# Group averages by shuffles on VectorE, the eviction at the head of its slot, and a new order of ScalarE's slot

## The chip, the cores and the metric

The kernel runs on one core of one Trainium2 chip. The metric is the device time of one execution in microseconds (us). Of the engines, TensorE (PE) multiplies, VectorE (DVE) and ScalarE (ACT) work on whole tiles, GpSimd (POOL) and SyncE (SP) only start transfers once the first image is in.

## What is computed

A group normalisation with 32 groups of 4 channels, a 2:4 sparsification of the activations and of the weights, a 3x3 convolution with bias, and the input added to the result:

```python
def _gn(v, G=32, eps=1e-5):
    g = v.reshape(B_, G, C_ // G, H_, W_)
    m = jnp.mean(g, axis=(2, 3, 4), keepdims=True)
    s = jnp.var(g, axis=(2, 3, 4), keepdims=True)
    return ((g - m) / jnp.sqrt(s + eps)).reshape(v.shape)

def nm_sparsify_last(t, m=4, n=2):      # keeps the 2 largest of each 4
    a = jnp.abs(t.reshape(-1, m))
    thr = jax.lax.top_k(a, n)[0][:, n - 1:n]
    return jnp.where((a >= thr) & (a != 0.0), t.reshape(-1, m), 0.0).reshape(t.shape)

# xs, ws: x and weight sparsified along the channels
out = conv(xs, ws, 3x3, padding 1) + bias_p[None, :, None, None]
x = x + out        # with _gn(x) as the convolution's input
```

x is 16 images of 128 channels by 112 x 112 pixels in float32. Channels lie on the 128 partitions, so a group is four neighbouring partitions.

## The kernel before

Each image is cut into 7 chunks of 16 rows (1792 pixels), so there are 112 chunks, and one **slot** of every engine's program belongs to one chunk t. The five engines have programs of their own, written out by hand, and semaphores between them: an engine runs its program strictly in the order written. In slot t:

- PE multiplies chunk t in two halves q = 0, 1. A half is 43 matmuls: `first_step` (6 corrections into the even bank, then 9 taps into the odd bank), `second_step` (12), `last_step` (6 corrections, 9 taps and one `inject`, L985, which adds the crossed term of the even bank to the odd one and signals `quad_done`). The order in a slot is second_step(t, 0), first_step(t, 1), last_step(t, 0), second_step(t, 1), first_step(t+1, 0), last_step(t, 1). Products are made of row sums and differences (`v16`, written by VectorE's `combine`) and of the two halves of the input in float16 (`x16`).
- VectorE does `cross` for each half (L710, needed by the inject), the 2:4 mask of chunk t+4 (`compare`: L647 to L655, `threshold`: L666, L668), the masked and centred input of chunk t+3 (`sparse`, L674), its low half (`low`, L680), `combine` of chunk t+2 (L689 to L692) and the eviction of the even rows of chunk t (`residual`, L721). Before those last two it waits for PE's slot t to be complete.
- ScalarE takes two snapshots of a bank for each half (`keep_m1`, L397, which second_step waits for, and `keep_both`, L405, which last_step waits for), evicts the odd rows (`evacuate_odd`, L417), writes seeds for the next use of the bank (`seed`, L432), adds the bias (L423), and does three or four long operations of 1792 elements: two sums for the next images' statistics (`add_up`, L443), `high` (L388) for chunk t+3 and `absolute` (L380) for chunk t+5, which takes the group mean off. For the first chunk of an image `absolute` waits for `negmean_kept` (L379), since it needs that image's mean.
- SP waits for the mask of a chunk, moves it between partition layouts by four transfers, and then loads a later chunk in the other layout (`xb`) by four. POOL stores a finished chunk and loads the chunk two images on into the same place.

Statistics of the next image are finished once in an image b, in three slots s: in slot `means_at(b) - 1` VectorE makes channel tuples and aggregates them (`finish_tuples`, `channel_stats`, `keep_shift`); in slot `means_at(b)` = 2 (3 for the first image) PE multiplies the channel means by a 128x128 averaging matrix `avg_c` in float32 (L914), VectorE copies the mean and its negative out of the bank (`keep_means`, L611, L612), PE averages the variances (L919) and VectorE adds EPS (`keep_var`, L621); in slot `use_at(b)`, the next one, ScalarE takes the root (L392) and VectorE makes the scale (`keep_scale`, L626 to L633). The first slots, 0 and 1, are written out by hand with `combine` in halves; the loop over slots begins with `HEAD` = 2.

Of the kernel before, what the change touches and what calls it, by code (L numbers as in the profile page):

```python
# [7 lines left out]
ALU = mybir.AluOpType  # L8
# [52 lines left out]
def conv_kernel(nc, x, weight, bias, ident, inject, avg_chan, out):  # L61
# [6 lines left out]
    with ExitStack() as ctx:  # L68
# [27 lines left out]
        avg_c = sb("avg_c", [P, P], F32)  # L96
# [20 lines left out]

        def stat_cell(b_set, n):

            return banks[:, b_set, 0, TPIX + n:TPIX + n + 1]  # L120

# [64 lines left out]
        group_mean = sem("group_mean")  # L186
# [4 lines left out]
        group_var = sem("group_var")  # L191
# [73 lines left out]

        def pix(k):
            return slice(k * CPIX, (k + 1) * CPIX)
# [5 lines left out]
        def _(sp):  # L273
# [17 lines left out]
            sp.dma_start(avg_c[:, :], avg_chan).then_inc(consts_in, 16)  # L291
# [74 lines left out]
        def _(act):  # L366
# [141 lines left out]
            def slot(i, b, p, s, t):  # L508
# [5 lines left out]
                keep_both(t, p, s, 0)  # L514
                if t == HEAD:
                    second_sum(4, True)
# [8 lines left out]
                for fi, fp, fk, before in sums_now[0:1]:  # L525
                    add_up(fi, fp, fk, False, before)
                evacuate_odd(t, p, s, 0)
                if exists(t + 2):
                    ni, nq, nk = ahead(i, p, s, 2)
                    seed(t + 2, nq, nk, 0)  # L530
                    add_bias(t + 2, ni, nq, nk)
                late = b == 0 and s == 3
# [11 lines left out]
                for fi, fp, fk, before in sums_now[0:1]:  # L544
                    add_up(fi, fp, fk, True, before + 1)
                for fi, fp, fk, before in sums_now[1:]:
                    add_up(fi, fp, fk, False, before)
                    add_up(fi, fp, fk, True, before + 1)
# [8 lines left out]
        def _(dve):  # L557
# [50 lines left out]
            def keep_means(n, p, b_set):  # L608

                dve.wait_ge(group_mean, n + 1)  # L610
                V.tensor_copy(params[:, p, 0:1], stat_cell(b_set, 0)).then_inc(mean_kept, 1)  # L611
                V.tensor_scalar(params[:, p, 1:2], stat_cell(b_set, 0), -1.0, None, ALU.mult).then_inc(negmean_kept, 1)  # L612
# [70 lines left out]
            def combine(c, i, p, k, lows):  # L683


                dve.wait_ge(lo_done, lows)
                ring = (p * CHUNKS + k) % 2
                d0, d1, d2, d3 = (x16[:, :, k * CROWS + n:k * CROWS + n + CROWS - 1:2, :] for n in range(4))
                V.tensor_tensor(v16[:, ring, 0], d0, d2, ALU.subtract)  # L689
                V.tensor_tensor(v16[:, ring, 1], d1, d2, ALU.add)  # L690
                V.tensor_tensor(v16[:, ring, 2], d2, d1, ALU.subtract)
                V.tensor_tensor(v16[:, ring, 3], d3, d1, ALU.subtract).then_inc(v_done, QUADS)  # L692
# [19 lines left out]
            def residual(t, k, p):  # L712
# [90 lines left out]
            keep_means(0, 0, SETS - 1)  # L803
# [3 lines left out]
            keep_var(0, SETS - 1)  # L807
# [41 lines left out]
            residual(1, 1, 0)  # L849
# [6 lines left out]
            def late_slot(i, b, p, s, t):  # L856
                cross(t, 0)
                sparse(t + 3, *ahead(i, p, s, 3))
                keep_means(b + 1, 1 - p, bank_set(p, s, -1))
                low(t + 3, *ahead(i, p, s, 3))  # L860
                compare(t + 4, *ahead(i, p, s, 4))
                cross(t, 1)
                threshold(t + 4, *ahead(i, p, s, 4))
                keep_var(b + 1, bank_set(p, s, -1))
                dve.wait_ge(quad_done, QUADS * (t + 1))
                combine(t + 2, *ahead(i, p, s, 2), t + 4)
                residual(t, s, p)

            def slot(i, b, p, s, t):
                if b == 0 and s == means_at(b):  # L870
                    late_slot(i, b, p, s, t)
                    return
                more = exists(t + CHUNKS)
                cross(t, 0)
                if exists(t + 4):
                    compare(t + 4, *ahead(i, p, s, 4))
                if s == means_at(b) and more:
                    keep_means(b + 1, 1 - p, bank_set(p, s, -1))
                if s == use_at(b) and more:
                    keep_scale(b + 1, 1 - p)  # L880
                if exists(t + 3):
                    sparse(t + 3, *ahead(i, p, s, 3))
                if exists(t + 4):
                    threshold(t + 4, *ahead(i, p, s, 4))
# [3 lines left out]
                if exists(t + 3):  # L888
                    low(t + 3, *ahead(i, p, s, 3))
# [3 lines left out]
                if s == means_at(b) and more:  # L893
                    keep_var(b + 1, bank_set(p, s, -1))
                if exists(t + 2):

                    dve.wait_ge(quad_done, QUADS * (t + 1))
                    combine(t + 2, *ahead(i, p, s, 2), t + 4 if exists(t + 3) else t + 3)
                if s == means_at(b) - 1 and more:
# [5 lines left out]
                else:  # L905
                    residual(t, s, p)
# [4 lines left out]
        def _(pe):  # L911
            def mean_products(n, b_set):
                pe.wait_ge(chan_stats, n + 1)
                nc.tensor.matmul(stat_cell(b_set, 0), avg_c[:, :], cstat[:, 0:1], start=True,  # L914
                                 stop=True).then_inc(group_mean, 1)

            def var_product(n, b_set):
                pe.wait_ge(chan_var, n + 1)
                nc.tensor.matmul(stat_cell(b_set, 1), avg_c[:, :], small[:, 1:2], start=True,  # L919
                                 stop=True).then_inc(group_var, 1)  # L920

# [66 lines left out]
            pe.wait_ge(consts_in, 48)  # L988
            mean_products(0, SETS - 1)
            var_product(0, SETS - 1)  # L990
# [12 lines left out]
            pe.wait_ge(var_eps, 1)  # L1003

            first_step(0, 0, 0, 0)

            def slot(i, b, p, s, t):
                more = exists(t + CHUNKS)
                second_step(t, p, s, 0)
                if s == use_at(b) and more:  # L1010

                    pe.wait_ge(negmean_kept, b + 2)
                    pe.wait_ge(var_eps, b + 2)
                first_step(t, p, s, 1)
                last_step(t, p, s, 0)
                if s == means_at(b) and more:

                    pe.wait_ge(even_done, t + 2)
                    mean_products(b + 1, bank_set(p, s, -1))
# [5 lines left out]
                if s == means_at(b) and more:  # L1025

                    var_product(b + 1, bank_set(p, s, -1))
# [28 lines left out]
```

## Time and profile before

| | us |
|---|---|
| median of 3 runs | 1907.03 (1906.21 to 1907.13) |
| time of the profiled execution | 1906.77 |
| its span, first to last instruction | 1905.0 |
| PE busy | 1842.2 (97%) |
| DVE busy | 1791.7 (94%) |
| ACT busy | 1393.7 (73%) |
| POOL busy | 123.0 (6%) |

A duration in a row is that of one instruction; neighbours on an engine overlap a little, so the distance from one start to the next is shorter than the duration. The chain of work that ended last is PE for 94% of the span.

### The profile page before, as it was taken

The numbers are of one execution on the slowest core, as the hardware profiler recorded it, in microseconds if no ns is written. First come the engines' busy times: TensorE is split into PE (matmuls) and PEld (weight loads), VectorE is DVE, ScalarE is ACT, GpSimd is POOL, SyncE is SP. The second block draws the span as 40 slices with busy tenths as digits, with TensorE's granted clock in tenths as the row PEclk, the third lists the DMA queues.
The fourth block names the chain that finished last, engine by engine and source line by source line (L and its number), as shares of the span: only waits on it lengthen the run. The fifth ranks groups of instructions, "written<-read, shape, count | busy, mean of one in ns | idle before, by whom it ended". The sixth has DMA issues, their size and how long they took to land.

```text
span 1905.0 us, 25503 instructions
## 1 busy us (share of the span) xinstructions
PE 1842.2 (97%) x9727; PEld 952.7 (50%) x9727; DVE 1791.7 (94%) x1993; ACT 1393.7 (73%) x1689; POOL 123.0 (6%) x242
## 2 busy tenths in 40 slices
PE   1979999999999999999999999999999999999999
PEld 0435455555555555555555555555555555555554
DVE  8999999999999999999999999999999999999982
ACT  6877777777778777777777778777777777775542
POOL 1000000000000000000000000000000000000000
PEclk9989999999999999999999999999999999999999
DMA  7545555555555545555555555555555555553311
GB/s 274 189 151 200 173 190 188 169 189 179 189 179 186 190 170 190 183 187 187 174 189 173 191 184 182 191 172 190 178 187 186 181 189 169 189 170 125 131 74 78
DMA packets 162202, 336.40 MB, mean 177 GB/s; under 512 B 75744, under 2 KB 133216, under 8 KB 162080
## 3 DMA queue, kind: packets, MB, share of 16 engines
q0 software_dynamic: 32192, 205.08, 29.2%
q1 hardware_dynamic: 129888, 129.69, 22.6%
q8 instruction: 77, 1.26, 0.3%
q14 instruction: 45, 0.37, 0.1%
HBM read 206.24 MB, written 102.76 MB: 162 GB/s over the span
## 4 chain that ended last, share of the span: by engine, by line
PE 94%; DVE 2%; ACT 1%; issue 1%; DMA 1%; SPq 0%; POOL 0%; ACTq 0%; DVEq 0%; POOLq 0%
PE banks L928 91%; PE banks L985 2%; DMA xs<-x 1%; ACT junk L443 0%; DVE x L680 0%; ACT x L388 0%; DMA xb<-x 0%; SPq L277 0%; ACT xb L380 0%; DVE v L703 0%; DVE v L704 0%; DVE tmp L647 0%; DVE tmp L648 0%; DVE v L705 0%; POOL xs L322 0%
## 5 line engine op out<-in xcount | busy, mean ns | idle before, releaser
L928 PE MATMUL banks<-x,w_hi 128*128 128x444 f16 (+3 forms) x4032 | 834.5, 352 | 0.0
L928 PE MATMUL banks<-v,w_sum 128*128 128x444 f16 (+1 forms) x2688 | 585.0, 354 | 12.9 <-issue 10.2
L928 PEld LDWEIGHTS banks<-x,w_hi 128*128 128x128 f16 x4032 | 395.4, 98 | 367.7 <-issue 2.7
L443 ACT ACTIVATE junk<-xs,shift 128x1792 f16<-128x1792 f32 x216 | 384.2, 1779 | 43.5 <-DVE shift L565 35.6
L928 PEld LDWEIGHTS banks<-v,w_sum 128*128 128x128 f16 x2688 | 263.7, 99 | 256.2 <-issue 14.3
L417 ACT ACTIVATE xs<-banks,w_pow 128x448 f32<-128x448 f32 x224 | 139.9, 625 | 269.9 <-PE banks L985 269.8
L928 PE MATMUL banks<-v,w_lo 128*128 128x444 f16 (+1 forms) x1344 | 328.3, 353 | 2.8 <-ACT m L405 2.8
L928 PE MATMUL banks<-v,w_hi 128*128 128x444 f16 (+1 forms) x1344 | 328.6, 354 | 0.0
L680 DVE SCALAR_TENSOR_TENSOR x<-z,params,x 128x1792 f16<-128x1792 f32 x112 | 233.2, 2082 | 19.7 <-ACT x L388 19.5
L674 DVE SCALAR_TENSOR_TENSOR z<-xs,params,mask_c 128x1792 f32<-128x1792 f32 x112 | 232.8, 2078 | 0.0
L668 DVE TENSOR_TENSOR mask_b<-xb,tmp 128x1792 uint8<-128x1792 f32 x111 | 224.8, 2025 | 3.8
L397 ACT ACTIVATE m<-banks 128x448 f16<-128x448 f32 x224 | 121.4, 542 | 144.5 <-PE banks L928 144.5
L388 ACT ACTIVATE x<-z,params 128x1792 f16<-128x1792 f32 x112 | 199.8, 1784 | 32.2 <-DVE z L674 32.0
L380 ACT ACTIVATE xb<-xb,params 128x1792 f32<-128x1792 f32 x111 | 197.1, 1776 | 3.9 <-DVE params L612 3.3
L928 PEld LDWEIGHTS banks<-v,w_lo 128*128 128x128 f16 x1344 | 131.6, 98 | 126.2 <-ACT m L405 3.7
L928 PEld LDWEIGHTS banks<-v,w_hi 128*128 128x128 f16 x1344 | 131.8, 98 | 123.4 <-issue 0.7
L432 ACT ACTIVATE banks<-xs,seed_bias,w_pow 128x448 f32<-128x448 f32 x224 | 163.0, 728 | 7.3
L354 POOL DMA_DIRECT2D out<-xs x111 | 59.6, 537 | 1327.7 <-DVE xs L721 1317.0
L689 DVE TENSOR_TENSOR v<-x 128x1792 f16<-128x1792 f16 x108 | 118.0, 1092 | 25.5 <-PE banks L985 20.3
L721 DVE SCALAR_TENSOR_TENSOR xs<-banks,w_pow,xs 128x896 f32<-128x896 f32 x111 | 127.1, 1145 | 6.0 <-PE banks L985 6.0
L647 DVE TENSOR_TENSOR tmp<-xb 128x896 f32<-128x896 f32 x111 | 120.4, 1085 | 0.1
L648 DVE TENSOR_TENSOR tmp<-xb 128x896 f32<-128x896 f32 x111 | 120.4, 1085 | 0.0
(90 smaller groups left out, 1224.8 us busy)
## 6 DMA issues: line engine op xcount, KB each, us to landing
xs<-x POOLq DMA_DIRECT2D x112, 896.0 KB, 4.8
xb<-x SPq DMA_DIRECT2D x444, 224.0 KB, 3.3
out<-xs POOLq DMA_DIRECT2D x111, 896.0 KB, 3.8
mask_c<-mask_b SPq DMA_DIRECT2D x448, 56.0 KB, 1.9
xs<-x SPq DMA_DIRECT2D x4, 224.0 KB, 4.0
v<-weight SPq DMA_DIRECT2D x1, 576.0 KB, 3.6
out<-xs POOLq DMA_DIRECT2D x1, 448.0 KB, 2.8
out<-xs SPq DMA_DIRECT2D x1, 448.0 KB, 2.5
```

The costliest lines, as they stand in the source:

```text
L380: nc.scalar.activation(blk, blk, ACT.Abs, bias=params[:, p, 1:2], scale=1.0).then_inc(abs_done, 1)
L388: nc.scalar.activation(rows(0, k), z[:, :], ACT.Copy, scale=params[:, p, 2:3]).then_inc(hi_done, 1)
L397: nc.scalar.activation(m16[:, q, :], banks[:, bank_set(p, s, q), 0, 0:TPIX], ACT.Copy, scale=2 * MSCALE).then_inc(m1_kept, 1)
L417: nc.scalar.activation(rows_of(p, s, 1)[:, q * QP:(q + 1) * QP, :], odd_bank(p, s, q), ACT.Copy, scale=w_pow[:, 3:4]).then_inc(odd_done, 1)
L432: nc.scalar.activation(odd_bank(p, s, q), rows_of(p, s, 1)[:, q * QP:(q + 1) * QP, :], ACT.Identity, bias=seed_bias[:, 0:1], scale=w_pow[: ...
L443: nc.scalar.activation(junk[:, :], xs[:, p, pix(k)], ACT.Square if square else ACT.Identity, bias=shift[:, 0:1], scale=1.0, accum_out=sums ...
L647: V.tensor_tensor(tmp[:, 0:2, :], blk[:, 0:2, :], blk[:, 2:4, :], ALU.min).then_inc(pair_min, 1)
L668: V.tensor_tensor(mask_b[:, :, :], blk, tmp[:, 1:2, :].to_broadcast([P, BLOCK, QPIX]), ALU.is_ge).then_inc(mask_done, 1)
L674: V.scalar_tensor_tensor(out=z[:, :], in0=xs[:, p, pix(k)], scalar=params[:, p, 0:1], in1=mask_c[:, :], op0=ALU.subtract, op1=ALU.mult).th ...
L680: V.scalar_tensor_tensor(out=rows(1, k), in0=z[:, :], scalar=params[:, p, 2:3], in1=rows(0, k), op0=ALU.mult, op1=ALU.subtract).then_inc(l ...
L721: V.scalar_tensor_tensor(out=rows_e, in0=e_banks, scalar=w_pow[:, 3:4], in1=rows_e, op0=ALU.mult, op1=ALU.add).then_inc(even_done, 1)
L928: return nc.tensor.matmul(dst[:, :, u:v], w, src[:, :, u + dx:v + dx], start=start, stop=stop, skip_group_check=True)
```

## The change

Four things are done. The averages over a group's four partitions are made on VectorE: `group_sum` shuffles a 128x1 column with its neighbour (lane xor 1), adds, shuffles with lane xor 2 and adds again; every one of these four operations waits for the one ahead of it (`group_step`). The products L914 and L919, their matrix and PE's waits for the statistics are gone. VectorE's slot t now begins with `residual(t - 1)`, followed by `combine` of chunk t+1 in two pairs with `cross(t, 0)` between them, where the slot before ended with `combine(t + 2)` and `residual(t)`; `cross(t, 1)` stands in front of `threshold`. `keep_var` moves to the slot after `keep_means`. ScalarE's slot evicts the second odd half of the chunk before, `absolute` and the bias stand ahead of the first odd eviction, and `high` ahead of `keep_m1`.

In the built program of the change each of the 64 shuffles is preceded by an instruction of its own that loads the lane selection; the wait of the shuffle stands on it.

```diff
@@ ScalarE, slot
                 keep_both(t, p, s, 0)
+                if t > HEAD:
+                    evacuate_odd(t - 1, *before(p, s), 1)
+                    if exists(t + 1):
+                        ni, nq, nk = ahead(i, p, s, 1)
+                        seed(t + 1, nq, nk, 1)
...
+                if exists(t + 2):
+                    add_bias(t + 2, *ahead(i, p, s, 2))
+                late = b == 0 and s == 3
+                if exists(t + 5) and t != 2 and not late:
+                    absolute(t + 5, *ahead(i, p, s, 5))
                 evacuate_odd(t, p, s, 0)
...
                 keep_both(t, p, s, 1)
+                if exists(t + 3) and not late:
+                    high(t + 3, *ahead(i, p, s, 3))
                 if exists(t + 1):
                     ni, nq, nk = ahead(i, p, s, 1)
                     keep_m1(t + 1, nq, nk, 0)
-                if exists(t + 3) and not late:
-                    high(t + 3, *ahead(i, p, s, 3))
-                if exists(t + 5) and t != 2:
+                if late:
                     absolute(t + 5, *ahead(i, p, s, 5))
...
-                evacuate_odd(t, p, s, 1)
-                if exists(t + 2):
-                    ni, nq, nk = ahead(i, p, s, 2)
-                    seed(t + 2, nq, nk, 1)
+                if t == LAST:
+                    evacuate_odd(t, p, s, 1)
@@ VectorE
+            def group_sum(col):
+
+                for n, turned_by in enumerate((1, 2)):
+                    src = col if n == 0 else turn[:, 1:2]
+                    group_step_done(V.stream_shuffle(turn[:, 0:1], src, [lane ^ turned_by for lane in range(32)]))
+                    group_step_done(V.tensor_tensor(turn[:, n + 1:n + 2], src, turn[:, 0:1], ALU.add))
+
+            def keep_means(n, p):
+
+                dve.wait_ge(chan_stats, n + 1)
+                group_sum(cstat[:, 0:1])
+                V.tensor_scalar(params[:, p, 0:1], turn[:, 2:3], 1.0 / BLOCK, None, ALU.mult).then_inc(mean_kept, 1)
+                V.tensor_scalar(params[:, p, 1:2], turn[:, 2:3], -1.0 / BLOCK, None, ALU.mult).then_inc(negmean_kept, 1)
...
-            def keep_var(n, b_set):
-                dve.wait_ge(group_var, n + 1)
-                V.tensor_scalar(small[:, 2:3], stat_cell(b_set, 1), EPS, None, ALU.add).then_inc(var_eps, 1)
+            def keep_var(n):
+                dve.wait_ge(chan_var, n + 1)
+                group_sum(small[:, 1:2])
+                V.tensor_scalar(small[:, 2:3], turn[:, 2:3], 1.0 / BLOCK, EPS, ALU.mult, ALU.add).then_inc(var_eps, 1)
@@ VectorE, slot
+                if t > HEAD:
+                    residual(t - 1, *before(p, s))
+                if s == use_at(b) and more:
+                    keep_var(b + 1)
+                if t > HEAD and exists(t + 1):
+                    combine_inner(t + 1, *ahead(i, p, s, 1), t + 3 if exists(t + 2) else t + 2)
                 cross(t, 0)
+                if t > HEAD and exists(t + 1):
+                    combine_outer(t + 1, *ahead(i, p, s, 1))
@@ PE
-                if s == means_at(b) and more:
-
-                    pe.wait_ge(even_done, t + 2)
-                    mean_products(b + 1, bank_set(p, s, -1))
                 second_step(t, p, s, 1)
...
-                if s == means_at(b) and more:
-
-                    var_product(b + 1, bank_set(p, s, -1))
```

The order on ScalarE, in the slot of the second image in which the third image's mean is made. Before, from the bias onwards (L423; L405 and L397 are the snapshots keep_both and keep_m1, L388 is high, L380 absolute, L443 a sum, L417 the odd eviction, L432 a seed):

```order
L423 ACTIVATE xs<-xs,bias_s 128x8x112 [waits z_done]
L405 ACTIVATE m<-banks 128x448 [waits crossed,both_done]
L397 ACTIVATE m<-banks 128x448 [waits m1_done]
L388 ACTIVATE x<-z,params 128x1792 [waits z_done]
L380 ACTIVATE xb<-xb,params 128x1792 [waits negmean_kept,xb_loaded1]
L443 ACTIVATE junk,sums<-xs,shift 128x1792 [waits summed]
L417 ACTIVATE xs<-banks,w_pow 128x4x112 [waits quad_done]
L432 ACTIVATE banks<-xs,seed_bias,w_pow 128x448 [waits odd_done]
```

After, from the same bias onwards (L421 the bias, L378 absolute, L415 the odd eviction, L430 the seed, L403 keep_both, L386 high, L395 keep_m1, L441 a sum):

```order
L421 ACTIVATE xs<-xs,bias_s 128x8x112 [waits z_done]
L378 ACTIVATE xb<-xb,params 128x1792 [waits negmean_kept,xb_loaded1]
L415 ACTIVATE xs<-banks,w_pow 128x4x112 [waits quad_done]
L430 ACTIVATE banks<-xs,seed_bias,w_pow 128x448 [waits odd_done]
L403 ACTIVATE m<-banks 128x448 [waits crossed,both_done]
L386 ACTIVATE x<-z,params 128x1792 [waits z_done]
L395 ACTIVATE m<-banks 128x448 [waits m1_done]
L441 ACTIVATE junk,sums<-xs,shift 128x1792 [waits summed]
```

The operation that waits for the negative mean has moved from behind both snapshots to ahead of both, and `high` from behind keep_m1 to ahead of it.

On VectorE in the same slot, before, from the eviction that ends the slot ahead to the masking of chunk t+3 (L721 residual, L710 cross, L647 to L655 compare, L611 to L616 keep_means, L674 sparse):

```order
L721 SCALAR_TENSOR_TENSOR xs<-banks,w_pow,xs 128x8x112 [waits biased,quad_done]
L710 TENSOR_TENSOR m<-m 128x448 [waits both_kept]
L647 TENSOR_TENSOR tmp<-xb 128x896 [waits mask_done,abs_done]
L648 TENSOR_TENSOR tmp<-xb 128x896
L653 TENSOR_TENSOR tmp<-tmp 128x448 [waits pair_min]
L655 TENSOR_TENSOR tmp<-tmp 128x448 [waits pair_max]
L611 COPY params<-banks 128x1 [waits group_mean]
L612 TENSOR_SCALAR params<-banks 128x1
L614 TENSOR_TENSOR small<-cstat,params 128x1 [waits mean_kept]
L616 SCALAR_TENSOR_TENSOR small<-small,cstat 128x1 [waits mean_off]
L674 SCALAR_TENSOR_TENSOR z<-xs,params,mask_c 128x1792 [waits mask_moved]
```

After, from the slot's start to the negative mean (L750 residual, L714 to L721 combine, L739 cross, L667 to L675 compare, L623 and L624 the group sum, L631 the negative mean):

```order
L750 SCALAR_TENSOR_TENSOR xs<-banks,w_pow,xs 128x8x112 [waits biased,quad_done]
L714 TENSOR_TENSOR v<-x 128x1792 [waits quad_done,lo_done]
...
L739 TENSOR_TENSOR m<-m 128x448 [waits both_kept]
...
L675 TENSOR_TENSOR tmp<-tmp 128x448 [waits pair_max]
L623 STREAM_SHUFFLE turn<-cstat 128x1 [waits chan_stats]
L624 TENSOR_TENSOR turn<-cstat,turn 128x1 [waits group_step]
L623 STREAM_SHUFFLE turn<-turn 128x1 [waits group_step]
L624 TENSOR_TENSOR turn<-turn 128x1 [waits group_step]
L630 TENSOR_SCALAR params<-turn 128x1 [waits group_step]
L631 TENSOR_SCALAR params<-turn 128x1
```

The four operations of `combine` now stand between the eviction and `compare`, and four chained operations ahead of the negative mean.

## Rows read from the trace of the kernel before

**Rows 1.** Waits of PE: who waited for whom, us in total, times, longest

```profile
PE banks L985 <- DVE m L710: 9.6, 2, 9.2
PE banks L928 <- ACT m L405: 2.8, 2, 1.9
```

**Rows 2.** Timeline of PE, then DVE, a slot with products: start, us, instruction

```profile
228.89 0.36 PE L985 MATMUL banks<-m,inject_s 128*128 128x448 f16 x1
229.09 0.28 PE L914 MATMUL banks<-cstat,avg_c 128*128 128x1 f32 x2
229.23 1.30 PE L928 MATMUL banks<-v,w_sum 128*128 128x448 f16 x6
...
237.58 0.28 PE L919 MATMUL banks<-small,avg_c 128*128 128x1 f32 x2
...
228.45 0.38 DVE L710 TENSOR_TENSOR m<-m 128x448 f16<-128x448 f16 x1
```

**Rows 3.** Timeline of PE, then DVE, an undisturbed slot near the end

```profile
1871.48 1.30 PE L928 MATMUL banks<-v,w_sum 128*128 128x448 f16 x6
...
1884.74 0.73 PE L928 MATMUL banks<-v,w_lo 128*128 128x448 f16 x3
...
1887.78 1.30 PE L928 MATMUL banks<-v,w_sum 128*128 128x448 f16 x6
...
1871.68 1.09 DVE L689 TENSOR_TENSOR v<-x 128x1792 f16<-128x1792 f16 x1 [4.93 <-PE banks L985]
```

**Rows 4.** Timeline of DVE around keep_means, keep_var and keep_scale

```profile
231.82 0.15 DVE L611 COPY params<-banks 128x1 f32<-128x1 f32 x1
231.89 0.15 DVE L612 TENSOR_SCALAR params<-banks 128x1 f32<-128x1 f32 x1
232.01 0.16 DVE L614 TENSOR_TENSOR small<-cstat,params 128x1 f32<-128x1 f32 x1
232.21 0.22 DVE L616 SCALAR_TENSOR_TENSOR small<-small,cstat 128x1 f32<-128x1 f32 x1
232.35 2.08 DVE L674 SCALAR_TENSOR_TENSOR z<-xs,params,mask_c 128x1792 f32<-128x1792 f32 x1
...
239.42 1.09 DVE L689 TENSOR_TENSOR v<-x 128x1792 f16<-128x1792 f16 x1
...
247.87 0.16 DVE L626 RECIPROCAL small<-small 128x1 f32<-128x1 f32 x1
...
248.59 2.08 DVE L674 SCALAR_TENSOR_TENSOR z<-xs,params,mask_c 128x1792 f32<-128x1792 f32 x1
```

**Rows 5.** Timeline of DVE, the slot in which the channel statistics are made

```profile
221.91 0.17 DVE L597 TENSOR_SCALAR tuple_tmp<-sums 128x7 f32<-128x7 f32 x1 [1.36 <-ACT junk L443]
...
222.53 1.09 DVE L689 TENSOR_TENSOR v<-x 128x1792 f16<-128x1792 f16 x1
...
226.54 0.24 DVE L606 BATCH_NORM_AGGREGATE cstat<-tuples 128x2 f32<-128x21 f32 x1
...
227.39 1.15 DVE L721 SCALAR_TENSOR_TENSOR xs<-banks,w_pow,xs 128x896 f32<-128x896 f32 x1
```

**Rows 6.** Timeline of ACT, a stretch without a wait inside it

```profile
236.15 1.77 ACT L380 ACTIVATE xb<-xb,params 128x1792 f32<-128x1792 f32 x1
237.83 1.77 ACT L443 ACTIVATE junk<-xs,shift 128x1792 f16<-128x1792 f32 x1
...
239.60 0.61 ACT L417 ACTIVATE xs<-banks,w_pow 128x448 f32<-128x448 f32 x1
...
240.92 0.52 ACT L405 ACTIVATE m<-banks 128x448 f16<-128x448 f32 x1
```

**Rows 7.** Timeline of SP's queue; then the page's DMA issues, last number us to landing

```profile
217.81 2.76 SPq L283 DMA_DIRECT2D mask_c<-mask_b  x4
220.61 3.04 SPq L277 DMA_DIRECT2D xb<-x  x4
...
xb<-x SPq DMA_DIRECT2D x444, 224.0 KB, 3.3
```

More of the change, by code:

```diff
@@ L47, with conv_kernel @@
 MSCALE = 2.0 ** -13
-def conv_kernel(nc, x, weight, bias, ident, inject, avg_chan, out):
+def conv_kernel(nc, x, weight, bias, ident, inject, out):
     x_chan = x.rearrange("b c h w -> b c (h w)")
@@ L264, in last_half, with before @@
             return slice((CHUNKS - 1) * CPIX + q * QROWS * W, (CHUNKS - 1) * CPIX + (q + 1) * QROWS * W)
+        def before(p, s):
+            m = CHUNKS * p + s - 1
+            return m // CHUNKS % 2, m % CHUNKS
         def pix(k):
@@ L681, in low, with transform, combine_inner, combine_outer @@
                                        op0=ALU.mult, op1=ALU.subtract).then_inc(lo_done, 1)
-            def combine(c, i, p, k, lows):
-                dve.wait_ge(lo_done, lows)
[L687 to L692, printed above, removed]
+            def transform(c, p, k):
+                ring = (p * CHUNKS + k) % 2
+                d = [x16[:, :, k * CROWS + n:k * CROWS + n + CROWS - 1:2, :] for n in range(4)]
+                return v16[:, ring], d
+            def combine_inner(c, i, p, k, lows):
+                dve.wait_ge(lo_done, lows)
+                dve.wait_ge(quad_done, QUADS * (c - 1))
+                v, (d0, d1, d2, d3) = transform(c, p, k)
+                V.tensor_tensor(v[:, 1], d1, d2, ALU.add)
+                V.tensor_tensor(v[:, 2], d2, d1, ALU.subtract)
+            def combine_outer(c, i, p, k):
+                v, (d0, d1, d2, d3) = transform(c, p, k)
+                V.tensor_tensor(v[:, 0], d0, d2, ALU.subtract)
+                V.tensor_tensor(v[:, 3], d3, d1, ALU.subtract).then_inc(v_done, QUADS)
             def combine_half(c, q):
@@ L806, in _ @@
             dve.sem_inc(w_ready, 1)
-            keep_var(0, SETS - 1)
+            keep_var(0)
             compare(0, 0, 0, 0)
@@ L854, in _, with slot @@
             combine_half(3, 1)
-            def late_slot(i, b, p, s, t):
-                cross(t, 0)
[L858 to L874, printed above, removed]
+            def slot(i, b, p, s, t):
+                more = exists(t + CHUNKS)
+                late = b == 0 and s == means_at(b)
+                if t > HEAD:
[4 more added lines that the diff above has]
+                    combine_inner(t + 1, *ahead(i, p, s, 1), t + 3 if exists(t + 2) else t + 2)
+                cross(t, 0)
+                if t > HEAD and exists(t + 1):
+                    combine_outer(t + 1, *ahead(i, p, s, 1))
+                if late:
+                    sparse(t + 3, *ahead(i, p, s, 3))
+                    keep_means(b + 1, 1 - p)
+                    low(t + 3, *ahead(i, p, s, 3))
                 if exists(t + 4):
                     compare(t + 4, *ahead(i, p, s, 4))
-                if s == means_at(b) and more:
-                    keep_means(b + 1, 1 - p, bank_set(p, s, -1))
+                if s == means_at(b) and more and not late:
+                    keep_means(b + 1, 1 - p)
                 if s == use_at(b) and more:
                     keep_scale(b + 1, 1 - p)
-                if exists(t + 3):
+                if exists(t + 3) and not late:
                     sparse(t + 3, *ahead(i, p, s, 3))
-                if exists(t + 4):
-                    threshold(t + 4, *ahead(i, p, s, 4))
                 if t == LAST:
@@ L887, in slot @@
                 cross(t, 1)
-                if exists(t + 3):
+                if exists(t + 4):
+                    threshold(t + 4, *ahead(i, p, s, 4))
+                if exists(t + 3) and not late:
                     low(t + 3, *ahead(i, p, s, 3))
@@ L892, in slot @@
                     finish_tuples(b + 1, sums_before(b + 2, 0))
-                if s == means_at(b) and more:
[L894 to L899, printed above, removed]
                     channel_stats()
@@ L911, in _ @@
         def _(pe):
[L912 to L920, printed above, removed]
             def product(dst, w, src, dx, start, stop):
```

53 lines of the change are left out of this document (18 added, 35 removed).

## The prediction

> **What bounds the kernel now.** I read the table of busy times first: PE has work for 97% of the span, VectorE for 94%, ScalarE for 73%. Two engines are close to full, so the question is who waits for whom in a slot, and that the timelines tell. An undisturbed slot of PE runs from one second_step to the next in 16.30 us (1871.48 to 1887.78) without a gap; nothing but fewer matmuls shortens it [rows 3]. What the change can win is what PE loses beside these slots. The waits of PE show 9.6 us for VectorE's cross, 9.2 of them one wait behind the first slots, and 2.8 us for a snapshot, 1.9 of them one [rows 1]; the start is VectorE's work, one operation behind the other. And once per image, in the slot with the two averaging products, a half lasts 8.35 us (229.23 to 237.58) where half of 16.30 is 8.15, and each product then takes 0.14 (229.09 to 229.23) [rows 2, 3]. The 0.20 is no cost of the product: cross ends at 228.45 + 0.38 = 228.83 and the inject starts 0.06 later [rows 2], so VectorE, at the end of its long statistics slot, is late there. The other half looks the same. So an image loses 2 x (0.20 + 0.14) = 0.68.
>
> **What the change removes.** Both products and both late crosses. VectorE's cross now comes behind one eviction and half a combine, some 3 us into the slot, where PE wants it at about 8. That saves 0.68 per image for the 14 images behind the first loop slots: 9.5 us. If that were all, the time would be 1897.
>
> **What it costs on VectorE.** A group sum is four chained operations. A small operation that waits for the one ahead starts 0.20 behind it (232.01 to 232.21); one that doesn't wait, 0.07 (231.82 to 231.89) [rows 4]. Four steps are 0.80. No shuffle is in the trace. Each is two instructions in the built program, the load of the lane selection and the shuffle. The load costs at least 0.07, what an operation that waits for nothing costs, and at most another 0.20 step [rows 4]; a shuffle quicker than the copy beside it is excluded by nothing, but 0.05 is all there is to win. I take 0.10 per shuffle, nearer the lower end since nothing waits between the two: a group sum is 1.00, between 0.70 and 1.20.
>
> The page "Vector Engine (DVE) Microarchitecture Reference" of the Trainium skill (section 3.8) says that the load has no tensor stream and that the selection stays until the next load. By it the load would sit at the 0.07 end, which takes 1.7 us off the sum. The page "VectorE: DVE Perf Modes" of the Trainium skill (section The DRAIN you can't avoid) says that a semaphore between two Vector operations costs nothing extra. By it a group sum would fall to about 0.4 and most of the stall below would go. The trace disagrees for operations this small (0.20 against 0.07) [rows 4]; rival 3 has the case.
>
> **Where these lie.** VectorE has slack: from combine to the start of keep_scale, that is combine, eviction, one cross and compare, it needs 247.87 - 239.42 = 8.45; sparse, threshold, the other cross and low are 239.42 - 232.35 = 7.07 less 0.18 for the old keep_var: 6.89 [rows 4]. A plain slot is 15.34 against PE's 16.30, so it catches up 0.96 per slot and starts a slot 0.20 behind PE's (1871.48 to 1871.68) [rows 3]. The statistics slot adds 0.62 + 0.85 = 1.47 [rows 5]; ScalarE's sum, for which VectorE waited 1.36 there before [rows 5], comes early enough now. So it enters the means slot 0.20 + 15.34 + 1.47 - 16.30 = 0.71 late. By itself that harms nobody.
>
> **The new wait.** In the means slot ScalarE's `absolute` for the new image's first chunk needs the negative mean, and it now stands ahead of an eviction, a seed and keep_both, which PE's last_step wants 13.26 into the slot (1871.48 to 1884.74) [rows 3]. Absolute takes 1.68 to the next start (236.15 to 237.83), eviction and seed 1.32 (239.60 to 240.92), keep_both 0.52 [rows 6], the hand-over 0.06 [rows 2]. So absolute must start by 13.26 - 0.06 - 0.52 - 1.32 - 1.68 = 9.68. VectorE reaches the shuffles at 0.71 + 8.45 = 9.16, spends 1.00, and the second multiplication ends 0.22 later (231.82 to 231.89 + 0.15) [rows 4]: 10.38, with the hand-over 10.44. **PE stalls 0.76.** Behind absolute wait two snapshots, the eviction and `high`; before, absolute stood behind them all and had the mean at 232.04 against its start at 236.15 [rows 4, 6].
>
> One slot on, `high` stands ahead of keep_m1, which PE wants at 16.30. cross(t, 1) waited for the late snapshot, so VectorE enters this slot at 13.99 + 4.90 - 17.06 = 1.83 (4.90 is the 6.89 above without sparse, 17.06 is PE's slot with the stall). Then 8.45, keep_var 1.07, keep_scale 0.72 (247.87 to 248.59) and sparse 2.08 [rows 4] make 14.15; high 1.68, snapshot 0.52 [rows 6] and the two hand-overs make 16.44: PE stalls 0.14 more. Together 0.90 against the 0.68 saved: **+0.22 per image, +3.1 for 14.**
>
> **The start and the first loop slots.** Up to the first matmul VectorE's chain gains two group sums, 2.00, less 0.15 in which it waited for a product: +1.85, on PE's path in full. In slot 3 the waits of 0.9 and 0.4 behind the long ones [rows 1] and 0.28 of products go; laid out again with the same durations, ScalarE still takes two long operations ahead of keep_both, and about 0.8 of waits come back: -0.8. In slot 4 VectorE is 2.25 late with the mask of chunk 7. From a mask to the last of SP's eight issues go 223.65 - 0.76 - 217.81 = 5.08 and 3.3 to landing [rows 7], so the block for `absolute` lands 10.65 into the slot, 0.97 behind the 9.68 above; before, this slot lost 0.2. +0.75. The head gives +1.8.
>
> **Sum.** 1906.77 + 3.1 + 1.8 = 1911.7; I say 1911.5. The profiled execution is 0.26 under the median of the runs, which I leave as it is. The same view of POOL and SP: a store starts some 3 us earlier than before and its successor too, nothing waits for these.
>
> **Rivals.** About 0.2% (3.8 us, so 1903.2 to 1910.8) is what a measurement of this kernel can tell from no change.
>
> 1. *Forecast:* the negative mean holds up ScalarE and costs a little more than the late crosses. 1909 to 1914, chance 0.36. Each 0.10 on a shuffle is 0.4 per image, 6 us.
> 2. *The same mechanism, cheaper:* shuffle and load cost the 0.20 of one step, or ScalarE's hand-overs are shorter. Stall near 0.6 against 0.68: 14 x -0.1 + 1.4: about 1905 to 1909, no change. 0.22.
> 3. *The stall doesn't form:* it needs the mean later than 9.68 - 0.06. VectorE would have to reach compare 0.8 earlier, which the 8.45 of a stretch without waits speaks against [rows 4], or chained small operations would have to cost 0.07, not 0.20. Then only savings and start count: 1906.8 - 9.5 + 1.8 = 1899, faster. 0.12.
> 4. *The block load is late as well (slower):* a block lands 8.4 behind its mask [rows 7]. Two slots behind the means, VectorE is 2.5 late, the mask of the slot before ends 0.5 into the slot and the block lands at 9.0, only 0.7 ahead of 9.68. The store, which started apart from these loads before, now falls into the same 5 us. If sharing costs the block 1.5 us, PE loses 0.8 more per image: 14 x 0.8 = 11: 1922. It decides from 0.7 us on; a longest landing isn't in these rows. 0.20.
> 5. *A dearer shuffle (slower):* 0.30 each instead of 0.10: 14 x 0.8 + 0.8 = 12 more: 1923. 0.10.
>
> **How the numbers follow.** Rival 1 is slower for two thirds (0.24), 4 and 5 wholly: 0.54. Same: a third of rival 1 (0.12) and rival 2 (0.22): 0.34. Faster: 0.12. The range 1903 to 1924 leaves out rival 3 and the tail of 4 and 5.
>
> **What would show it.** In the profile after: PE waits for ScalarE's keep_both some 14 times, once per image, about 0.8 each; ScalarE's absolute waits for VectorE's L631, about 3.5 us each time (from 6.8 to 10.4 in the slot); no waits of PE for cross behind the first image; an image 0.2 longer while PE's plain slots stay 16.30; first matmul 1.9 later. A start of shuffle to add of 0.30. If PE waits for keep_both in other slots too, with absolute waiting for the block, it is rival 4. If PE has no wait at all in the loop, rival 3. Wrong would also be the whole layout if VectorE didn't catch up to 0.2 by the next statistics slot.

## The result, and the profile after

| | before | after |
|---|---|---|
| median of 6 runs, us | 1906.95 | 2017.59 (2011.82 to 2020.71) |
| profiled execution, us | 1906.77 | 2019.24 |
| its span, us | 1905.0 | 2017.5 |
| PE busy, us | 1842.2 | 1866.7 |
| mean granted clock of PE | 0.996 | 0.982 |

The ratio is 1.0579 (95% interval 1.0562 to 1.0595): the changed kernel is 110 us slower. The forecast was 1911.5, range 1903 to 1924. The sign was right, the size was not: what sets off the 110 us is a late block load, to which the prediction gave a rival of its own, at a tenth of its price.

The page after: busy times, the chain that ended last by engine and by line, and the transfers (KB each, median us from issue to landing).

```profile
PE 1866.7 (93%) x9663; PEld 945.7 (47%) x9663; DVE 1807.3 (90%) x2185; ACT 1388.8 (69%) x1689; POOL 123.0 (6%) x242
...
DVE 30%; DMA 23%; SPq 17%; ACT 14%; issue 9%; PE 6%; POOL 0%; ACTq 0%; DVEq 0%; POOLq 0%
DMA xb<-x 22%; DVE mask_b L688 10%; SPq L282 10%; ACT xb L378 8%; SPq L276 8%; PE banks L931 6%; DVE tmp L686 3%; DVE x L700 3%; ACT m L403 3%; ACT xs L415 3%; DVE tmp L667 1%; DVE tmp L668 1%; DVE v L715 1%; DVE v L720 1%; DVE v L721 1%
...
xb<-x SPq DMA_DIRECT2D x444, 224.0 KB, 4.3
out<-xs POOLq DMA_DIRECT2D x111, 896.0 KB, 5.8
```

Before, PE made up 94% of the chain; now it is 6%, and the chain is shared out between VectorE, a transfer, SP's queue and ScalarE. That is the mark of a loop through several engines and a transfer. A block's loads land 4.3 us after their issue and no longer 3.3 [rows 7]; a store lands after 5.8, where the page of the kernel before has 3.8:

```profile
out<-xs POOLq DMA_DIRECT2D x111, 896.0 KB, 3.8
```

The waits after: who waited for whom, us in total, times, longest.

```profile
ACT xb L378 <- DMA xb<-x: 298.3, 88, 7.7
DVE m L739 <- ACT m L403: 158.4, 100, 4.6
...
ACT xb L378 <- DVE params L631: 88.9, 15, 7.0
PE banks L931 <- ACT m L403: 87.3, 83, 5.0
...
PE banks L988 <- DVE m L739: 9.6, 2, 9.2
```

PE waits 83 times for keep_both, where the forecast had some 14; VectorE waits 100 times for it; ScalarE waits 88 times for a block. The long wait behind the first slots is what it was [rows 1].

One turn of the loop, in the chain view of the changed kernel (start, us, what; L688 ends the mask, L282 moves it, L276 loads the block, L378 is absolute, L415 the eviction, L403 keep_both, L739 cross, L686 the threshold):

```profile
993.21 2.04 DVE mask_b L688
995.26 0.57 SPq L282
...
998.09 0.60 SPq L276
...
1000.02 6.91 DMA xb<-x
1006.95 1.79 ACT xb L378
1008.74 0.53 ACT xs L415
...
1009.96 0.53 ACT m L403
1010.51 0.04 DVE m L739
...
1010.82 0.63 DVE tmp L686
1011.47 2.04 DVE mask_b L688
1013.53 0.57 SPq L282
```

The mask of one chunk is done at 995.26, that of the next at 1013.53: 18.27 us a turn, where PE needs 16.30 for a slot [rows 3]. 11.69 of it lie between the mask and absolute, 6.58 between absolute and the next mask. This turn is one of the longer ones: the next takes 10.25 (1013.53 to 1023.78) and the same 6.6: 16.8. Over the middle of the kernel (300 to 1700 us) the 69 waiting absolutes start 10.3 us behind the first move of their mask in the median, so a median turn is 16.9.

What else ran then, in the timeline of the changed kernel, POOL and then PE:

```profile
999.14 0.54 POOL L352 DMA_DIRECT2D out<-xs  x1 [9.96 <-ACT xs L415]
...
1010.54 0.74 PE L931 MATMUL banks<-v,w_lo 128*128 128x448 f16 x3 [0.78 <-ACT m L403]
```

The store of a finished chunk starts 1.05 us behind the first of the block's four loads, 1.2 in the median over the middle of the kernel. Before, it started 5.7 behind it, when the block was about to land.

The loss is not spread evenly. Of the 112.5 us between the two profiled executions, 48.8 lie in 90 ordinary slots behind the first image, half a microsecond each, and 56.0 in the 15 slots in which a mean is made, 3.7 each; 5.6 lie in the first image's slots and 2.0 ahead of them. One slot with a mean, PE, VectorE and ScalarE of the changed kernel:

```profile
958.90 1.30 PE L931 MATMUL banks<-v,w_sum 128*128 128x448 f16 x6
...
975.31 1.24 PE L931 MATMUL banks<-v,w_lo 128*128 128x448 f16 x3 [2.99 <-ACT m L403]
...
980.04 1.30 PE L931 MATMUL banks<-v,w_sum 128*128 128x448 f16 x6
...
962.19 1.15 DVE L750 SCALAR_TENSOR_TENSOR xs<-banks,w_pow,xs 128x896 f32<-128x896 f32 x1
...
952.27 1.79 ACT L378 ACTIVATE xb<-xb,params 128x1792 f32<-128x1792 f32 x1 [3.25 <-DMA xb<-x]
971.72 1.79 ACT L378 ACTIVATE xb<-xb,params 128x1792 f32<-128x1792 f32 x1 [5.97 <-DVE params L631]
```

Here absolute waits for the mean and not for its block. It starts 19.45 us behind the one before it (952.27 to 971.72): a second loop, with no transfer in it, from absolute over keep_both and cross to VectorE, and through VectorE's whole slot with the statistics to the negative mean. Since the first loop keeps VectorE late, it has nothing caught up when it comes to this slot: it enters it 3.29 us behind PE (958.90 to 962.19). PE then waits 2.99, its matmuls behind the wait are slow, and the slot lasts 21.14 (958.90 to 980.04).

### The profile page after: what moved, and what is told of

Same layout as the page of the kernel before. It is cut to its first block, busy times and chain, and to the rows that moved or that the text cites. A ratio compares the mean times of both kernels' runs of the same rounds, so it can differ in the third digit from the quotient of the medians.

```text
span 2017.5 us, 25535 instructions
## 1 busy us (share of the span) xinstructions
PE 1866.7 (93%) x9663; PEld 945.7 (47%) x9663; DVE 1807.3 (90%) x2185; ACT 1388.8 (69%) x1689; POOL 123.0 (6%) x242
## 4 chain that ended last, share of the span: by engine, by line
DVE 30%; DMA 23%; SPq 17%; ACT 14%; issue 9%; PE 6%; POOL 0%; ACTq 0%; DVEq 0%; POOLq 0%
DMA xb<-x 22%; DVE mask_b L688 10%; SPq L282 10%; ACT xb L378 8%; SPq L276 8%; PE banks L931 6%; DVE tmp L686 3%; DVE x L700 3%; ACT m L403 3%; ACT xs L415 3%; DVE tmp L667 1%; DVE tmp L668 1%; DVE v L715 1%; DVE v L720 1%; DVE v L721 1%
## 5 line engine op out<-in xcount | busy, mean ns | idle before, releaser
L931 PE MATMUL banks<-x,w_hi 128*128 128x444 f16 (+3 forms) x4032 | 845.3, 356 | 0.0
L378 ACT ACTIVATE xb<-xb,params 128x1792 f32<-128x1792 f32 x111 | 198.4, 1788 | 387.2 <-DMA xb<-x 298.3
L931 PE MATMUL banks<-v,w_lo 128*128 128x444 f16 (+1 forms) x1344 | 333.4, 357 | 87.7 <-ACT m L403 87.3
L441 ACT ACTIVATE junk<-xs,shift 128x1792 f16<-128x1792 f32 x216 | 384.6, 1781 | 8.5 <-DMA xs<-x 7.7
L931 PEld LDWEIGHTS banks<-v,w_sum 128*128 128x128 f16 x2688 | 263.5, 98 | 263.7 <-DVE v L734 16.3
L931 PE MATMUL banks<-v,w_hi 128*128 128x444 f16 (+1 forms) x1344 | 334.8, 359 | 0.0
L931 PEld LDWEIGHTS banks<-v,w_lo 128*128 128x128 f16 x1344 | 124.9, 98 | 233.7 <-ACT m L403 126.4
L739 DVE TENSOR_TENSOR m<-m 128x448 f16<-128x448 f16 x224 | 86.7, 387 | 158.4 <-ACT m L403 158.4
L688 DVE TENSOR_TENSOR mask_b<-xb,tmp 128x1792 uint8<-128x1792 f32 x111 | 224.8, 2025 | 3.8
L386 ACT ACTIVATE x<-z,params 128x1792 f16<-128x1792 f32 x112 | 199.2, 1778 | 16.2 <-DVE z L694 15.9
L403 ACT ACTIVATE m<-banks 128x448 f16<-128x448 f32 x224 | 119.4, 533 | 124.4 <-PE banks L931 124.4
L430 ACT ACTIVATE banks<-xs,seed_bias,w_pow 128x448 f32<-128x448 f32 x224 | 162.9, 728 | 7.3
L395 ACT ACTIVATE m<-banks 128x448 f16<-128x448 f32 x224 | 119.9, 535 | 54.2 <-PE banks L931 54.2
L415 ACT ACTIVATE xs<-banks,w_pow 128x448 f32<-128x448 f32 x224 | 139.4, 622 | 24.6 <-PE banks L988 24.5
L750 DVE SCALAR_TENSOR_TENSOR xs<-banks,w_pow,xs 128x896 f32<-128x896 f32 x111 | 127.0, 1144 | 15.9 <-PE banks L988 15.6
L667 DVE TENSOR_TENSOR tmp<-xb 128x896 f32<-128x896 f32 x111 | 120.1, 1082 | 0.1
```

The source lines that it names most:

```text
L378: nc.scalar.activation(blk, blk, ACT.Abs, bias=params[:, p, 1:2], scale=1.0).then_inc(abs_done, 1)
L386: nc.scalar.activation(rows(0, k), z[:, :], ACT.Copy, scale=params[:, p, 2:3]).then_inc(hi_done, 1)
L403: nc.scalar.activation(m16[:, 2, :], banks[:, bank_set(p, s, q), 0, 0:TPIX], ACT.Copy, scale=MSCALE).then_inc(both_kept, 1)
L415: nc.scalar.activation(rows_of(p, s, 1)[:, q * QP:(q + 1) * QP, :], odd_bank(p, s, q), ACT.Copy, scale=w_pow[:, 3:4]).then_inc(odd_done, 1)
L430: nc.scalar.activation(odd_bank(p, s, q), rows_of(p, s, 1)[:, q * QP:(q + 1) * QP, :], ACT.Identity, bias=seed_bias[:, 0:1], scale=w_pow[: ...
L441: nc.scalar.activation(junk[:, :], xs[:, p, pix(k)], ACT.Square if square else ACT.Identity, bias=shift[:, 0:1], scale=1.0, accum_out=sums ...
```

## The experiments

Each is the changed kernel with one edit unless it says otherwise; a ratio is against the kernel before, on the same chip.

### Absolute back behind the snapshots

```diff
@@ ScalarE, slot
-                if exists(t + 5) and t != 2 and not late:
-                    absolute(t + 5, *ahead(i, p, s, 5))
                 evacuate_odd(t, p, s, 0)
...
-                if late:
+                if exists(t + 5) and t != 2:
                     absolute(t + 5, *ahead(i, p, s, 5))
```

> The changed kernel with one operation moved back: absolute stands behind high and keep_m1 on ScalarE, as before. Theory A (a loop closes: the mask of chunk t+4 is moved, the block of chunk t+6 is loaded behind it, absolute waits for the block, keep_both waits behind absolute, cross behind keep_both and the next mask behind cross): the loop is open, PE's slots are 16.30 us again, the time is 1906.8 - 9.5 + 1.8 = about 1899, and ScalarE hardly waits for a block. Theory B (the rest of the new order, or the shuffles and means, cost the 110 us): it stays above 1990.

1900.49 us, ratio 0.9969 (0.9956 to 0.9983). One line in another place gives 117 us back and makes the kernel 6 us faster than before. The store takes nearly as long as in the changed kernel (5.8), a load of the block a little more than before:

```profile
xb<-x SPq DMA_DIRECT2D x444, 224.0 KB, 3.6
out<-xs POOLq DMA_DIRECT2D x111, 896.0 KB, 5.6
```

Its PE waits 1.2 us for keep_both in all. That 3.6 is a median over single loads and hides that the last of a block's four is late: from the first move of the mask to that landing this kernel takes 10.2 us in the median, the changed one 10.3 and the kernel before 8.5. So neither VectorE's new slot nor the shuffles cost the 110 us, and a slow store and a late block alone cost nothing.

### The store after the block

```diff
@@ POOL, slot
                 pool.wait_ge(even_done, t + 3)
+                if t > HEAD and exists(t + 6):
+                    buf, uses = xb_use(*ahead(i, p, s, 6))
+                    pool.wait_ge(xb_loaded[buf], 64 * uses)
                 pool.dma_start(out_chan[b, :, pix(s)], xs[:, p, pix(s)]).then_inc(stored[p][s], 16)
```

> The changed kernel, but POOL stores chunk t only after the block of chunk t+6 has landed, so that the store no longer runs beside the block's load; the order on ScalarE and VectorE is untouched. Theory A with collision (a block takes 10.3 to 11.7 us from its mask because the store shares the DMA engines; undisturbed 8.4, and 8.4 + 6.6 = 15.0 is under 16.3): the loop is there but too short to bind, time about 1912, as was forecast. Theory C (the place of absolute alone suffices, the store is innocent): 2010 to 2020, unchanged.

1906.52 us, ratio 1.0002 (0.9991 to 1.0013). No order on a compute engine was touched, and 111 us are gone. The page and the waits of this kernel:

```profile
xb<-x SPq DMA_DIRECT2D x444, 224.0 KB, 3.3
out<-xs POOLq DMA_DIRECT2D x111, 896.0 KB, 3.8
```

```profile
ACT xb L381 <- DMA xb<-x: 92.8, 64, 3.8
...
PE banks L934 <- ACT m L406: 8.8, 15, 1.4
```

Both transfers land as before the change. (The load of the next x chunk, which follows a store, starts later too; the small store below tells the two apart.) ScalarE still waits for 64 blocks, which start it 8.5 us behind the mask in the median and not 10.3; PE no longer notices, as 8.5 + 6.6 = 15.1 is under 16.3. The slots with a mean are short again as well: they last 0.7 us beyond 16.30 on average, and 4.2 in the changed kernel. The collision is needed for the loss.

### Cross behind the threshold

```diff
@@ VectorE, slot
-                cross(t, 1)
+                if t == LAST:
+                    cross(t, 1)
                 if exists(t + 4):
                     threshold(t + 4, *ahead(i, p, s, 4))
+                if t < LAST:
+                    cross(t, 1)
```

> The changed kernel with VectorE's cross(t, 1) behind threshold again, so that the mask no longer waits for keep_both; absolute stays ahead of keep_both and the collision stays. Theory A: the loop is open, VectorE catches up, a block that lands 11.7 us behind its mask comes about 8.6 us into the slot, ahead of the 9.7 at which PE begins to lose: 1912 to 1925. Theory C: the block is late by itself, in or out of a loop: above 1980.

1910.60 us, ratio 1.0021 (1.0009 to 1.0032), a little under the range expected. The collision is still there: ScalarE waits for 60 blocks, 10.4 us behind the mask in the median, as in the changed kernel; over all blocks the last load lands 10.0 behind it. But the next mask no longer waits for keep_both, so a late block makes no later block, and PE waits 18 times, 7.6 us in all. The closed loop is needed too: neither a late block nor absolute's place ahead of keep_both costs 110 us by itself.

### A sixteenth of the store

```diff
@@ POOL, slot
-                pool.dma_start(out_chan[b, :, pix(s)], xs[:, p, pix(s)]).then_inc(stored[p][s], 16)
+                pool.dma_start(out_chan[b, :, s * CPIX:s * CPIX + W], xs[:, p, s * CPIX:s * CPIX + W]).then_inc(stored[p][s], 16)
```

> The changed kernel, but a store writes one row of a chunk and not sixteen, so most of the output is left out; order and waits are the same. Theory A with collision: the block lands some 8.4 us behind its mask, time about 1912. Theory C: above 2000. If the load of the next x chunk, which now starts some 4 us earlier, collides in the store's place, something between.

1915.90 us (1910.96 to 1919.90), ratio 1.0046 (1.0016 to 1.0075). This kernel leaves out most of the output. The bytes of the store are what lengthens the block's way: with a sixteenth of them the median from mask to waiting absolute is 8.4 us, though the store starts as early as in the changed kernel. The 9 us that remain over the late store fit the load of the next x chunk, which now starts where the end of the store was; the longest of these ways is 12.7 us. That last was not tried by itself.

### The block ahead of the mask

```diff
@@ SP, slot
-                move_mask(t)
+                sp.wait_ge(mask_done, t + 1)
                 ahead_by = 3 if t < 2 else 2
                 if t != 2 and exists(t + ahead_by):
                     ...
                     load_block(2 * fi + fp, fk, xb[:, buf, :, :], xb_loaded[buf])
+                move_mask(t)
```

> The changed kernel, but SP starts the four loads of a block ahead of the four moves of the mask and not behind them: the way from mask to block loses the 2.5 us of four issues, the store still starts where it did. If what costs is the length of the loop (10.3 to 11.7 us from mask to block, and 6.6 on to the next mask, against 16.3), it falls to 14.4 to 15.8 and stops binding: 1905 to 1915. If the collision costs whenever it happens, whatever the loop's length: above 1980.

1912.92 us, ratio 1.0033 (1.0021 to 1.0045). Here the block's four loads no longer queue behind four others. The store now starts 4.2 us behind the first of them in the median, beside the moves of the mask, and lands after 4.7 us:

```profile
1062.89 2.52 SPq L276 DMA_DIRECT2D xb<-x  x4
1065.46 2.56 SPq L281 DMA_DIRECT2D mask_c<-mask_b  x4
```

```profile
ACT xb L378 <- DMA xb<-x: 11.0, 10, 3.0
```

From the mask to the block's landing it is 6.0 us in the median and not 10.3, of which 2.5 are the queue and the rest the collision, which this edit takes from the block as well; so it doesn't part the two. ScalarE waits for 10 blocks, not 88. That the loop's length against PE's slot decides, and not the collision as such, rests on the two edits that left the block late, absolute back (10.2) and cross behind the threshold (10.0). All the edits that shorten the loop or cut it end within 10 us of the kernel before.

### What the wait for the mean costs

The late store of above, and the absolute of an image's first chunk alone behind the snapshots:

```diff
+                first_of_image = (s + 5) % CHUNKS == 0
-                if exists(t + 5) and t != 2 and not late:
+                if exists(t + 5) and t != 2 and not late and not first_of_image:
                     absolute(t + 5, *ahead(i, p, s, 5))
...
-                if late:
+                if late or (exists(t + 5) and t != 2 and first_of_image):
                     absolute(t + 5, *ahead(i, p, s, 5))
```

> The changed kernel with the late store of the run before it, and in addition the absolute of an image's first chunk alone (the one that needs the new mean) behind high and keep_m1; all others stay ahead. It asks what the wait for the mean costs, which was forecast at 0.6 us per image with the shuffle at a plain step. Theory D (the mean holds absolute, absolute holds keep_both, PE waits once per image): the 8.8 us of PE's waits for keep_both in the run before go, 1906.5 - 8.8 = about 1898. Theory E (these waits are of blocks that land late, the mean is innocent): 1904 to 1907, unchanged.

1897.28 us, ratio 0.9950 (0.9937 to 0.9964); 9.2 us less than with the late store alone, where 8.8 were expected. PE's waits for keep_both fall from 8.8 us (15 times) to 1.1 (2 times). So the mechanism on which the forecast rested is real, once per image: 13 of the 15 waits stand in slots with a mean, most of them 0.41 us, 0.61 on average. The same edit without the late store, which would show what the wait for the mean costs inside the closed loop, was not run.

### The shuffles alone

The kernel before with `group_sum`, the new keep_means and keep_var in their old places, and without the products and PE's waits for the statistics:

```diff
@@ PE, slot
-                if s == means_at(b) and more:
-                    pe.wait_ge(even_done, t + 2)
-                    mean_products(b + 1, bank_set(p, s, -1))
...
-                if s == means_at(b) and more:
-                    var_product(b + 1, bank_set(p, s, -1))
@@ VectorE, keep_means
-                dve.wait_ge(group_mean, n + 1)
+                dve.wait_ge(chan_stats, n + 1)
+                group_sum(cstat[:, 0:1])
```

> The kernel before with one part of the change alone: the group averages by shuffles on VectorE, every other order as before. Two group sums of 0.8 us stand in VectorE's chain, of which the first lies ahead of a cross that was 0.2 late already; the products of 0.28 per image go. Theory F (every step on VectorE's late chain is paid): per image -0.28 + 0.8, for 15 images +8, and +1.5 at the start: about 1916. Theory G (VectorE has room there): -0.28 x 15 + 1.5, about 1904.

1926.48 us, ratio 1.0103 (1.0089 to 1.0116): slower than either theory. The timeline of this kernel, VectorE and then PE, in the slot with the means:

```profile
234.99 0.01 DVE L619 LOAD_MASK_SELECT turn<-cstat  x1
234.99 0.15 DVE L619 STREAM_SHUFFLE turn<-cstat 128x1 f32<-128x1 f32 x1
235.18 0.16 DVE L620 TENSOR_TENSOR turn<-cstat,turn 128x1 f32<-128x1 f32 x1
...
240.88 0.38 DVE L726 TENSOR_TENSOR m<-m 128x448 f16<-128x448 f16 x1
```

```profile
232.25 1.30 PE L944 MATMUL banks<-v,w_sum 128*128 128x448 f16 x6
...
241.32 0.36 PE L1001 MATMUL banks<-m,inject_s 128*128 128x448 f16 x1 [0.95 <-DVE m L726]
...
249.55 0.36 PE L1001 MATMUL banks<-m,inject_s 128*128 128x448 f16 x1
...
258.22 0.36 PE L1001 MATMUL banks<-m,inject_s 128*128 128x448 f16 x1 [0.36 <-DVE m L726]
```

From the second_step at 232.25 to the inject at 241.32 are 9.07 us where an undisturbed half has 8.15 - 0.20 = 7.95, so this cross costs 1.12; two halves on, from one inject to the next, it is 258.22 - 249.55 - 8.15 = 0.52. The expectation had priced the first of these crosses and left out the later one; that VectorE carries the second sum's 0.8 into the slot after fits it. In the old order the shuffles cost about 1%; with VectorE's new slot no cross is late for them (PE waits 9.6 us for cross, 2 times, as before). That part of the change does what it is for.

### Two candidates

Hoisting a cross in the part written out by hand, on top of absolute back in its place:

```diff
@@ VectorE, ahead of the loop over slots
             residual(1, 0, 1)
+            cross(2, 0)
             compare(5, 0, 0, 5)
@@ slot
-                cross(t, 0)
+                if t > HEAD:
+                    cross(t, 0)
```

> A candidate that should beat both: the changed kernel with absolute back in its old place, and the cross of chunk 2, first half, ahead of compare(5) in the part of VectorE's program written out by hand. There PE waited 9.2 us with VectorE in front of it. ScalarE's keep_both(2, 1) still comes only after its two long sums, so of the 9.2 us some 4 to 5 are won and the rest comes back as a wait for it: 1900.5 - 4.5 = about 1896. If VectorE's lag behind the first slots then costs PE as much again: 1900.

1898.30 us, ratio 0.9956 (0.9942 to 0.9970): 2.2 us better than without it, half of what was expected. The wait of 9.2 became one for keep_both in the next step, which stands behind ScalarE's long sums:

```profile
113.54 1.30 PE L931 MATMUL banks<-v,w_lo 128*128 128x448 f16 x3 [6.99 <-ACT m L403]
```

All three edits together (late store, first absolute back, hoisted cross):

> The best version that the runs point to: late store, the absolute of an image's first chunk behind the snapshots, and the hoisted cross of chunk 2. Hoisting gave 2.2 us to the kernel with absolute back (1900.5 to 1898.3). If the two add up: 1897.3 - 2.2 = about 1895. If what the hoist wins is given back because VectorE is later with the mask of chunk 7 while absolute still stands ahead of keep_both: 1897 to 1900.

1896.96 us, ratio 0.9956 (0.9943 to 0.9970). That is the lowest median, but 0.3 us from the 1897.28 without the hoist, and its ratio is no lower (0.9956 against 0.9950), so the hoist gives nothing here that can be told from the spread. Both beat the kernel before by some 9.5 us.

## Why the prediction was wrong, point by point

- **The failed step** is the block load: "From a mask to the last of SP's eight issues go 223.65 - 0.76 - 217.81 = 5.08 and 3.3 to landing", taken for 8.4 us everywhere. 3.3 was a median from a kernel in which the store started only as the block was about to land, and the change moves the store. It measured 10.3 in the median and 11.7 in the turn shown. In the first slot where it mattered, the block was forecast 10.65 us into the slot; the slot begins at 138.02 and absolute at 152.89: 14.9. The mask was about as late as forecast (2.37 into the slot against 2.25), the way from it to absolute took 12.50. PE lost 5.03 there and not 0.97:

```profile
140.39 2.51 SPq L282 DMA_DIRECT2D mask_c<-mask_b  x4
...
152.89 1.79 ACT L378 ACTIVATE xb<-xb,params 128x1792 f32<-128x1792 f32 x1 [7.67 <-DMA xb<-x]
...
156.47 1.30 PE L931 MATMUL banks<-v,w_lo 128*128 128x448 f16 x3 [5.03 <-ACT m L403]
```

- **Rival 4** had named the collision and gave the price "0.8 more per image". It asked only of one slot per image whether a block comes too late, as though VectorE caught up 0.96 in every other. That step is the second that failed: with the mask behind cross and cross behind keep_both, a late absolute makes the next mask late, so nothing is caught up. The loop adds 0 while it is under 16.3, and its excess in every slot when above. The layout had each link of it (8.4, 1.68, 1.32, 0.52, cross and threshold 2.9) and never summed them. With the hand-overs they make 15.0, so 1.3 us more in the transfer is enough to lose time in every slot; rival 4 had 1.5, the runs show 1.8 (10.3 against 8.5).
- **"So it enters the means slot 0.71 late"** failed by the same step, and half of the loss is there. With the late store it is 0.71 to the hundredth (1365.56 to 1366.27), in the changed kernel 3.29. So absolute waits 5.97 for the mean and not 3.5, and PE 2.99 and not 0.76. The prediction's own last sign of being wrong, that VectorE might not catch up by the next statistics slot, is what happened.
- **"nothing waits for these"**, said of a store that starts earlier, was wrong in the same way: nobody waits for the store, but the block shares the engines with it.
- **Seen from PE** the 110 us are its waits for keep_both, 87.3 against 2.8, and slower matmuls: it is busy 24.5 us more with 64 matmuls fewer. In the slot with a mean that is shown above, the matmuls behind the wait take 4.73 (975.31 to 980.04) where they otherwise take 3.04 (1884.74 to 1887.78) [rows 3]. The sum had no term for this.
- **The wait for the mean was right**, and its size nearly so. A slot of its kind with the late store shows VectorE's negative mean at 1375.57, absolute at 1375.81 after a wait of 3.40 (forecast about 3.5), and PE loses 0.61 per image on average. The forecast said 0.76 because it put 0.10 on a shuffle; the load of the lane selection shows 0.01 us and shuffle to add is 0.19 (234.99 to 235.18), a plain step. A group sum is 0.78 (1374.72 to 1375.50 with the late store), not 1.00, and even the 0.07 that was taken for the load's least was too much. The further 0.14 in the slot behind it (the terms given add up to 16.47 and not 16.44) is not there: that slot lasts 16.29. In rival 3 the mean has to come earlier than 9.68 - 0.06, not later.
- **Two pages.** "Vector Engine (DVE) Microarchitecture Reference" of the Trainium skill (section 3.8) has the load without a tensor stream; the rows agree with a load that costs next to nothing, 0.01 us. "VectorE: DVE Perf Modes" of the Trainium skill (section The DRAIN you can't avoid) has the semaphore cost nothing extra, measured on eight tensor copies; for columns of one element the rows disagree, 0.19 with one against 0.07 without [rows 4].
- **Saving and start** were right together: the kernel with the late store came out at 1906.5. The forecast's sum without its 0.10 per shuffle, its rival 2, says 1906.8. The start and slot 3 (+1.85 and -0.8) put the next slot 1.05 behind where it was; it began at 138.02 against 137.26, 0.76 behind.

## What to carry to other kernels

When an order is changed, follow each wait until it comes back to where it began, transfers included, and compare the sum of that loop with the time of a slot: below it costs nothing, above it costs its excess every time, and the slack that a rare long slot had counted on is gone. A time to landing holds for the traffic that it was measured in, and a change that starts a large store earlier changes that traffic. An operation that waits for a transfer belongs behind the short operations that others wait for.

## What the runs showed of the hardware

- A store of 896 KB and four loads of 224 KB that start within about a microsecond of each other land after 5.8 and 4.3 us in the median, apart after 3.8 and 3.3.
- A shuffle of a 128x1 column is no dearer than an addition: 0.15 us, and the load of its lane selection 0.01 us.
- After PE had waited 5.03 us, its granted clock was 0.50 in the stretch from 156.40 to 157.80 and 1.00 again from 160.00 on: three matmuls took 1.10 us from start to start (156.47 to 157.57) where three otherwise take 0.57. That is the lower of the two levels of its clock (1.2 and 2.4 GHz), and it adds to what a wait costs. Behind the first image the granted clock is at this level after 11 of the 14 waits in slots with a mean (2.2 to 3.3 us), and after none of the shorter ones, the longest 1.42.
